# Attention with a mixture of experts: the experts moved between attention units 11 and 12, direct scatter and gather, split v for two pairs, norms and routing inside units

## The edit

The program is written anew with the loops unrolled. The experts run between units 11 and 12. Tokens are scattered from `xn` without staging, four scatters a unit from unit 4 on; results are written in sorted order, and each token gathers its two rows by their positions in units 12 to 19. The sums, the gates (with a sigmoid from exp and reciprocal), and the final norms of three of the four batch rows are put into units. Projections read weights and tokens in place, not copies for each unit. v is computed from split operands for two pairs of heads at a time, half of the keys in each unit. The negated maximum is one instruction, and the scale is folded into the weights of q.

```diff
-            def project_v(u, slot, b, at):
-                w = columns(wqkv_flat, at, P)
-                for jt in range(BT):
-                    last = nc.tensor.matmul(misc[b][:, jt * P:(jt + 1) * P], x_unit[:, slot, jt * P:(jt + 1) * P], w,
-                                            start=True, stop=True)
+            def project_v(c, bank):
+                m, part = c // 2, c % 2
+                b, pairs = 2 * m // PAIRS, slice(2 * m % PAIRS, 2 * m % PAIRS + 2)
+                hi, lo = w_hi[:, pairs, 2, :], w_lo[:, pairs, 2, :]
+                for j in range(2):
+                    at = b * SEQ + (2 * part + j) * P
+                    to = bank[:, j * 2 * P:(j + 1) * 2 * P]
+                    nc.tensor.matmul(to, xT_hi[:, at:at + P], hi, start=True, stop=False)
+                    nc.tensor.matmul(to, xT_hi[:, at:at + P], lo, start=False, stop=False)
+                    last = nc.tensor.matmul(to, xT_lo[:, at:at + P], hi, start=False, stop=True)
+                last.then_inc(v_ready, 1)
...
-                sp.dma_start(w_unit[:, slot].bitcast(F32), w_src.bitcast(F32)).then_inc(unit_loaded[slot], 16)
-                sp.dma_start(x_unit[:, slot, :], x_src).then_inc(unit_loaded[slot], 16)
...
-                nc.vector.reduce_max(row_max[:, kind, its], score[:, its, :], AX_X).then_inc(max_ready, 1)
-                dve.wait_ge(max_ready, n + 1)
-                nc.vector.tensor_scalar(exp_bias[:, kind, its], row_max[:, kind, its], -SCALE, None, ALU.mult)\
+                nc.vector.tensor_reduce(exp_bias[:, kind, its], score[:, its, :], AX_X, ALU.max, negate=True)\
...
+            for u in range(UNITS):
+                n = STEPS * u
+                if u == MOE_AT:
+                    all_experts()
+                scores(n)
+                if u + 1 < UNITS:
...
+                    project(u + 1, 0, first_bank(u), q_ready)
...
+                    project(u + 1, 1, second_bank(u), k_ready)
+                if u >= 1:
+                    transposes(n - 2)
+                scores(n + 1)
...
+                    project_v(u + 2, first_bank(u))
+                if u >= 1:
+                    transposes(n - 1)
+                scores(n + 2)
...
+                if u >= 2:
+                    out_project(u - 2, second_bank(u))
+                transposes(n)
+                scores(n + 3)
+                transposes(n + 1)
...
+                    attend(u - 1, first_bank(u))
+            transposes(STEPS * UNITS - 2)
+            out_project(UNITS - 2, second_bank(UNITS))
+            transposes(STEPS * UNITS - 1)
+            attend(UNITS - 1, first_bank(UNITS))
...
+            def all_experts():
...
+                for i in range(SLOTS):
+                    if i + 1 < SLOTS:
+                        transpose_rows(i + 1)
+                    gate_and_up(i)                      # loads the expert's number
+                    if i >= 1:
+                        transpose_hidden(i - 1)
+                    if i >= 2:
+                        down_product(i - 2)             # loads it again
...
+            for u in range(UNITS):
+                n = STEPS * u
+                normalise(n)
+                move(u, 0)                              # one scatter or gather
+                normalise(n + 1)
+                if u in STATS_AT:                       # 16, 19, 26
+                    last_rstd_of(STATS_AT.index(u))     # waits for VectorE's variance
+                normalise(n + 2)
+                normalise(n + 3)
+                for part in range(1, STEPS):
+                    move(u, part)
+                if u in GATES_AT:                       # 15, 17, 19, 21
+                    gates(GATES_AT.index(u))            # four 128x512 operations
+            last_rstd_of(BATCH - 1)
...
+                copy_probsT(n + 1)                      # VectorE, end of unit u
...
+                for t in (2 * (u - COMBINE_FROM), 2 * (u - COMBINE_FROM) + 1):
+                    if 0 <= t < TILES:
+                        combine(t)
+                inverse(n + 3)
+                if u in GATES_AT:
+                    sigmoid(GATES_AT.index(u))
+                if u in STATS_AT:
+                    last_statistics(STATS_AT.index(u))
+                if u in FINISH_AT:                      # 17, 20, 27
+                    finish(FINISH_AT.index(u))
+            copy_probsT(STEPS * UNITS - 2)
+            add_proj(UNITS - 2)
+            copy_probsT(STEPS * UNITS - 1)
+            add_proj(UNITS - 1)
+            last_statistics(BATCH - 1)
+            finish(BATCH - 1)
...
-            nc.gpsimd.indirect_dma_start(out=results, ... rows_index[:, s:s + 1] ..., in_=result[:, s, :])
+                sp.dma_start(results[i * P:(i + 1) * P, :], result[:, i % RING, :]).then_inc(returned[i % RING], 16)
...
-            sp.dma_start(by_slot[:, s], rows[:, s:s + 1, :].to_broadcast([P, RINGS, ROW])).then_inc(blank_moved, 16)
+                nc.gpsimd.dma_start(by_slot[:, s], rows[:, s:s + 1, :].to_broadcast([P, RINGS, D])).then_inc(blank_moved, 16)
```

More of the change, by code:

```diff
@@ L51 @@
 RINGS = -(-SLOTS // RING)
-ROW = D + 2
 CHUNKS = [128, 128, 96]
 NC = len(CHUNKS)
+V_SLOTS = 3
 A, B = 0, 1
+MOE_AT = 12
+SCATTER_FROM = 4
+GATHER_FROM = MOE_AT
+COMBINE_FROM = GATHER_FROM + 1
+GATES_AT = [COMBINE_FROM + 2 * b + 2 for b in range(BATCH)]
+STATS_AT = [16, 19, 26]
+FINISH_AT = [u + 1 for u in STATS_AT]
 def program(nc, x_in, wqkv_in, wo_in, gamma_in, beta_in, router_in, gate_up_in, down_in, out):
@@ L156, in program @@
+        probsT = sb("probsT", [P, 2, 2, BT, SEQ])
+        even = probsT[:, 0].rearrange("p h j i -> p (h j i)")
+        rows_t = even[:, 0:2 * P].rearrange("p (s t) -> p s t", s=2)
+        hidden_t = even[:, 2 * P:2 * P + 2 * NC * P].rearrange("p (s c t) -> p s c t", s=2, c=NC)
+        result = even[:, 8 * P:8 * P + RING * D].rearrange("p (s d) -> p s d", s=RING)
         attnT = sb("attnT", [P, SEQ])
-        bank = [ctx.enter_context(nc.psum_tensor(f"bank{i}", [P, SEQ], F32)) for i in range(3)]
+        rows = sb("rows", [P, RING, D])
@@ L252, in is_first, with of_group, tokens_of, z_of @@
[L252 to L260, removed]
+        def of_group(t, g):
+            return t[:, g * BT:(g + 1) * BT, :]
+        def tokens_of(b):
+            return slice(b * SEQ, (b + 1) * SEQ)
+        def z_of(b):
+            return z_first[:] if b == 0 else of_group(xn, b)
+        def first_bank(u):
+            return misc[u % 2]
@@ L263, in _, with second_bank, stacks_of, v_chunks_for @@
+        def second_bank(u):
+            return misc[(u + 1) % 2]
+        def stacks_of(u):
+            return 16 * STACK_DMAS * (u // 2 + 1)
+        def v_chunks_for(u):
+            return 2 * (u // 2) + 2
+        block = ctx.enter_context(nc.Block())
         @block.sync
         def _(sp):
[L265 to L270, removed]
@@ L290, in stack_unit @@
+            sp.dma_start(wqkv[:, SPLITS[1]], wqkv_in[:, SPLITS[1]]).then_inc(wqkv_loaded[1], 16)
+            for g in range(2, GROUPS):
+                sp.dma_start(of_group(x, g), of_group(x_in, g)).then_inc(x_loaded[g], 16)
+            def stack_unit(u):
+                slot = u % 2
+                for heads in (((A,), (B,)) if u == 0 else ((A, B),)):
                     for ready, src, stacks in ((q_hi_ready, q_hi, [q_stack[0:DH, slot]]),
@@ new lines, in _ @@
+            stack_unit(0)
+            for u in range(UNITS):
+                if u == MOE_AT:
+                    for g in range(GROUPS):
+                        sp.wait_ge(scattered[g], 16 * BT * CHOICES)
+                    for i in range(RING):
+                        load_rows(i)
+                    for i in range(SLOTS):
+                        if i + RING < SLOTS:
+                            load_rows(i + RING)
+                        if i >= 2:
+                            return_rows(i - 2)
+                    return_rows(SLOTS - 2)
+                    return_rows(SLOTS - 1)
+                load_weights(u)
+                if u + 1 < UNITS:
+                    stack_unit(u + 1)
+                if u in FINISH_AT:
+                    store(FINISH_AT.index(u))
@@ L354, in _ @@
+            store(BATCH - 1)
+            sp.wait_ge(stored, 16 * BATCH)
         @block.gpsimd
@@ new lines, in gather @@
+            def gather(c):
+                t, k = c // CHOICES, c % CHOICES
+                if c == 0:
+                    for s in range(RING):
+                        pool.wait_ge(returned[s], 16 * ((SLOTS - s + RING - 1) // RING))
+                    pool.wait_ge(up_ready, SLOTS)
+                if t >= RING:
+                    pool.wait_ge(combined, t - RING + 1)
+                nc.gpsimd.indirect_dma_start(out=gathered[:, t % RING, k, :], out_offset=None, in_=results,
+                                             in_offset=bass.IndirectOffsetOnAxis(ap=position_int[:, c:c + 1], axis=0),
```

(227 more changed lines are left out.)

957 lines of the change are left out of this document (345 added, 612 removed).

## What the kernel has to compute

```python
x = h                                            # (4, 512, 128), float32
xn = _layernorm(x)
# attention, 16 heads of 64, on xn
q, k, v = (xn @ Wq), (xn @ Wk), (xn @ Wv)        # (b, s, 16, 64)
scores = jnp.einsum('bind,bjnd->bijn', q, k) * SCALE
probs = jax.nn.softmax(scores, axis=2)
attn_vec = jnp.einsum('bijn,bjnd->bind', probs, v).reshape(b, s, H * DH)
s = _layer_norm(xn + attn_vec @ Wo, gamma, beta)
# 8 experts of 352, the best 2 of each token, on xn
probs = jax.nn.softmax(xn @ router_w.T)
top_w, top_idx = jax.lax.top_k(probs, 2)
y = sum over the two: top_w * ((silu(xn @ gate.T) * (xn @ up.T)) @ down.T)
return x + s * _silu(y)
```

## Baseline

| | |
|---|---|
| time, median of 3 runs | 640.59 us (638.99 to 641.08) |
| span of the profiled execution (no other time of that execution is recorded) | 640.2 us |
| TensorE matmul busy | 582.7 us (91%) |
| VectorE busy | 460.6 us (72%) |
| ScalarE busy | 355.7 us (56%) |
| GpSimd busy | 287.6 us (45%) |
| mean granted TensorE clock, share of full | 0.963 |
| chain that ended last, shares | PE 79%, DVE 6%, DMA 4%, sync queue 4%, issue 3% |

### Its profile

One profiled execution on the slowest core, in us unless ns is written; L12 is line 12 of the kernel. 1 busy time (PEld: TensorE's weight loads), 2 busy tenths in 40 slices (PEclk: granted clock), 3 DMA queues, 4 the chain that ended last, 5 costly groups with the idle time before them and its releaser, 6 DMA issues.

```text
span 640.2 us, 13375 instructions
## 1 busy us (share of the span) xinstructions
PE 582.7 (91%) x3352; PEld 421.5 (66%) x3353; DVE 460.6 (72%) x986; ACT 355.7 (56%) x832; POOL 287.6 (45%) x502
## 2 busy tenths in 40 slices
PE   3938899999999999999999999999999989999940
PEld 2826567767777776766777777676677557777730
DVE  6675977777878888787778887778778636666615
ACT  2444566666666666666666666666666533333411
POOL 3121444545445454455544445454554505555532
PEclk9967999999999999999999999999999989999975
DMA  6995356655566666655556666666558512112114
GB/s 230 181 236 136 83 150 152 168 135 139 135 149 154 153 154 154 160 153 135 139 135 152 153 155 154 154 154 156 135 139 201 190 42 54 55 54 54 42 59 162
DMA packets 62096, 88.03 MB, mean 138 GB/s; under 512 B 9488, under 2 KB 26768, under 8 KB 61952
## 3 DMA queue, kind: packets, MB, share of 16 engines
q1 hardware_dynamic: 59808, 83.15, 51.8%
q0 software_dynamic: 2272, 4.69, 2.3%
HBM read 12.30 MB, written 8.40 MB: 32 GB/s over the span
## 4 chain that ended last, share of the span: by engine, by line
PE 79%; DVE 6%; DMA 4%; SPq 4%; issue 3%; ACT 1%; POOL 1%; DVEq 0%; POOLq 0%; ACTq 0%
PE bank L1007 17%; PE score L981 10%; PE score L982 9%; PE bank L995 8%; PE extra L995 8%; PE score L1110 6%; PE bank L1017 4%; PE bank L969 4%; SPq L298 2%; PE bank L921 2%; PE bank L923 2%; PE bank L922 2%; PE extra L1127 2%; PE bank L1117 2%; DMA tokens_t<-tokens_t 1%
## 5 line engine op out<-in xcount | busy, mean ns | idle before, releaser
L395 POOL TENSOR_SCALAR probs<-probs,inv_sum 128x512 f32<-128x512 f32 x256 | 174.0, 691 | 239.3 <-DVE inv_sum L751 237.7
L511 ACT ACTIVATE probs<-score,exp_bias 128x512 f32<-128x512 f32 x256 | 173.4, 683 | 49.9 <-DVE exp_bias L745 49.8
L743 DVE TENSOR_REDUCE row_max<-score 128x2 f32<-128x1024 f32 x128 | 156.6, 1223 | 49.4 <-PE score L982 49.2
L521 ACT ACTIVATE late<-bank 128x512 f32<-128x512 f32 x128 | 76.3, 596 | 87.7 <-PE bank L995 87.6
L1007 PE MATMUL bank<-late,v_unit 128*64 128x512 f32 x512 | 123.8, 605 | 0.0
L981 PE MATMUL score<-k_hi_stack,q_stack 128*128 128x512 f32 x256 | 114.8, 448 | 3.5 <-DMA k_lo_stack<-k_lo 3.3
L982 PE MATMUL score<-k_lo_stack,q_stack 128*128 128x512 f32 x256 | 102.6, 401 | 0.0
L764 DVE COPY late<-extra 128x512 f32<-128x512 f32 x128 | 87.4, 683 | 9.4 <-PE extra L995 9.4
L981 PEld LDWEIGHTS score<-k_hi_stack,q_stack 128*128 128x128 f32 x256 | 49.2, 192 | 59.5 <-ACT probs L511 48.3
L995 PE MATMUL extra<-ident,probs 128*128 128x128 f32 x512 | 77.9, 275 | 5.2 <-DVE late L764 5.2
L995 PE MATMUL bank<-ident,probs 128*128 128x128 f32 x512 | 77.9, 275 | 4.8 <-POOL probs L395 3.6
(11 more groups left out here) (131 smaller groups left out, 792.1 us busy)
## 6 DMA issues: line engine op xcount, KB each, us to landing
k_hi_stack<-k_hi SPq DMA_DIRECT2D x128, 128.0 KB, 2.3
k_lo_stack<-k_lo SPq DMA_DIRECT2D x128, 128.0 KB, 2.3
w_unit<-wqk_split SPq DMA_DIRECT2D x32, 256.0 KB, 2.3
tokens_t<-tokens_t SPq DMA_DIRECT2D x32, 256.0 KB, 2.3
q_stack<-q_hi SPq DMA_DIRECT2D x64, 128.0 KB, 2.3
q_stack<-q_lo SPq DMA_DIRECT2D x64, 128.0 KB, 2.4
sorted_rows<-rows SPq DMA_DIRECT2D x4, 650.0 KB, 10.9
rows<-sorted_rows SPq DMA_DIRECT2D x39, 65.0 KB, 1.8
```

Of the source, the lines that this page charges most:

```text
L395: nc.gpsimd.tensor_scalar(probs[:, kind, it, :], probs[:, kind, it, :], inv_sum[:, kind, it:it + 1], 1.0, ALU.mult, ALU.mult)\
L511: nc.scalar.activation(probs[:, kind, it, :], score[:, it, :], ACT.Exp, bias=exp_bias[:, kind, it:it + 1], scale=SCALE, accum_out=exp_sum[ ...
L521: nc.scalar.activation(probsT[:, slot, kind, :, it * P:(it + 1) * P], tr_bank[0][:].rearrange("p (j i) -> p j i", i=P), ACT.Copy)\
L743: nc.vector.reduce_max(row_max[:, kind, its], score[:, its, :], AX_X).then_inc(max_ready, 1)
```

## A guess before measuring

TensorE was taken to set the pace in the attention units, busy for all 64.00 us of 264 to 328 us. The terms summed as 640 - 8 - 4 - 4 - 11 - 4 + 8 = 617; predicted 616 us, range 598 to 636.

## Measured

The edit cost 3.6% of the run time.

The new kernel takes 663.06 us (median of 4 runs, 662.5 to 664.31) against 640.84 us for the kernel before, measured beside it: a ratio of 1.0356, 95% interval 1.0331 to 1.0381. It is slower by 22 us where 24 us less were forecast, and lies outside the stated range of 598 to 636 us.

A forecast was written before the change was run, and what follows sets the result against it.

The forecast's parts named there:

- start: Before the first units: the late token copy goes and copies and blank fill leave the q/k stacking queue; 8 us off.
- gap ahead of the experts: Between last normalisation and first expert matmul: the gap of 12 us goes, draining and refilling units costs about 8; net -4.
- expert stage: 98 us for 39 tiles: final norms leave its loop, but each tile loads its expert number twice; -4 us.
- tail: After the experts: scattered results, gather, silu and final sums go into units, leaving about 14 us beyond the last softmax; net -11.
- the products with v: Attention units: one v product for two pairs, 24 split matmuls of 256 columns for 32 of 128; -4 us over all.
- crowded units: Units 13 to 27: in-order gates, gathers and norms on GpSimd and VectorE, with a variance wait; +8 us over seven units.
- The strongest way to the other side: Waits break lockstep by 3 us in 15 crowded units, second load adds 0.4 a tile: about 670; slower overall 0.09.

## Afterwards

### Why the prediction was wrong

The prediction was 616 us; the kernel took 663.06. The main cause is that the moved duties met each other and the gathers in units 15 to 21: with nothing changed but the units in which gates and final variances stand, each alone and behind the last gather, the kernel took 643.09 us, 20.0 less. The next is the two loads of the expert's number in each tile, 13.0 us against one load at the tile's head, then the last scatter, which held back the experts, 7.0 us. With these three and the zero fill's place changed together it took 615.65 us.

Term by term, forecast and measured in the profiled spans: start -8 and -1.3, gap ahead of the experts -4 and -1.3, expert stage -4 and +7.4, tail -11 and -4.1, the products with v -4 and -4.4 (21 ordinary spacings), crowded units +8 and +24.6; together -23 and +21. That the kernel with four edits comes out at the forecast number is luck: there the experts and their edges give back 16 us of a forecast 8, the start 5 of 8 and the tail 4 of 11, and the duties cost 5 where 8 were forecast.

*Crowded units, priced at +8 over seven units.* This is the term that failed most: the seven spacings from unit 15 to unit 22 took 126.3 us against 101.7, +24.6. The mechanism was named (GpSimd in order behind a variance that VectorE gives at its unit's end, and gates ahead of the next normalisation), the size was not. Three things were left out. VectorE's reciprocal of 128x512, 3.35 us each time, had no price at all, though it stands between a unit's last work and the next maximum. In unit 17 it is followed by the last sums of a batch row, 9.2 us of VectorE in one piece. In unit 19 it delays the variance, and GpSimd waits 8.41 us for it with two normalisations behind. Moving the gates out of units 17 and 19 alone gave back 12.6 us (650.44), putting GpSimd's wait one unit later alone gave 5.8 (657.29). That a wait for a variance is not dear in itself, unit 26 shows: it too holds a variance, with no gather, gate or reciprocal near it, and the next units follow after 14.3 us. Spread over units of their own, the same duties cost 5 us in all.

The last sums have one more part. Four operations of 128x128 with both tensors in SBUF took 4.91 us while GpSimd ran its gates and 1.1 us with the gate in another unit. The Trainium skill, page "SBUF — State Buffer", section "Who interferes with whom", says that a VectorE instruction with two SBUF inputs contends with a GpSimd instruction that reads SBUF, and that the port pair they contend for is an exclusive lock; the trace agrees, with up to 2.05 us for an operation that takes 0.35 alone.

*Expert stage, -4.* It took 106.4 us against 99.0, +7.4. The prediction saw that each tile loads its number twice and let the norms that left the loop outweigh it. The part without the loads held: with one load at the tile's head the stage takes 92.3 us, 6.7 less than before. The loads were put too low: two of them, each with its address directly ahead of a product, cost 0.29 us of a 2.58 us tile, all of it as a gap ahead of the gate product. TensorE was 97% busy in this stage before (19.35 of 20 us), so a gap there had little idle time to fall into.

*Gap ahead of the experts, -4.* The gap of 12 us before the first expert product was said to go, and draining and refilling the units to cost 8 in its place. Both together cost 10.8 us, so the net is -1.3. The last scatter is why: the program still scattered four times a unit up to the end of unit 11, the last scatter landed at 218.36 us, the rows were read until 220.21, and the first product stood at 222.38, 16 us after that unit's output projection. With five scatters a unit the first product stood 4.4 us earlier, its first tiles ran at the full clock, and the kernel took 656.05 us, 7.0 less. At the other edge the first transposes behind the experts start 7 us after the last expert product.

*Start, -8.* Measured -1.3 at the projection in unit 3, where runs with the same start differ by up to 1.7 us, so the gain is hardly more than none. The late token copy did go, but the zero fill, which had followed the first stacking of q and k, now goes out ahead of it from GpSimd's queue, and the last transfer of the first stack takes 6.31 us to land. The first score product came at 28.67 us, against 24.03 before; with the fill in units 1 and 2 (and three other edits, none of which moves this product alone) it came at 20.28.

*Tail, -11.* The tail was meant to fall to about 14 us behind the last softmax. It is 20.2 us, from the last exponential's end at 641.09 us to the end of the span: 1.6 us for GpSimd's normalisation, 3.7 for the transposes, a projection and their copies, 3.7 for the last product with v, 1.9 for its copy and projection, 4.6 for the sum and the norm, and 4.6 from the issue of the store to the end. Against the 24.3 us that followed the last expert product before, the gain is 4.

*Ordinary units, -4 for v.* Right in kind, and somewhat small: a spacing is 14.3 us against 14.5, which makes about 6 us over 32 units, and six products of v take 0.70 us where the eight before took 0.89. That TensorE sets the pace there held too.

*The strongest way to the other side* named the two largest causes: waits that break the lockstep, and the second load, for about 670 us. Its sum comes to 670 without its last term, half the gain at the start, and to 674 with it; and it had 45 us in 15 crowded units where 24.6 in seven were measured, so its closeness to 663 is in part chance. All slower outcomes had a chance of 0.09, too little for terms of which none had been read from a row at the size of the operations to come.

### What to carry to other kernels

Where in-order engines run in lockstep, price a moved duty by the longest stretch in which an engine serves nobody else, not by its busy time: the same operations cost 26 us over ordinary units when crowded, and 5 us when spread. Write down for each unit what every engine's queue holds between two hand-overs, above all a wait on one engine for another's end-of-unit result, and keep such duties in separate units. On the engine that sets the pace, count the register loads too, and look at what stands directly behind them.

### What the runs showed of the hardware that was not expected

- A VectorE reciprocal of 128x512 in SBUF takes 3.35 us, where a copy of the same size from PSUM takes 0.69 and the addition of a constant in SBUF ahead of it 0.41 (the shortest of four).
- A VectorE operation of 128x128 with two SBUF inputs grew from 0.35 to as much as 2.05 us beside GpSimd's 128x512 operations on SBUF.
- A stall costs more than its length. From 381 to 507 us the granted TensorE clock is 0.93 of 2.4 GHz, where it is 1.00 in the units before the experts. After TensorE's wait of 5.65 us in unit 17 it is 0.50 (1.2 GHz) from 430 to 433 us; the score products that follow the waits in units 17 and 19 start 0.43 us apart, later ones 0.23.
- Two register loads a tile on TensorE, each with a matmul's address worked out directly ahead of the product, made a tile 2.58 us that takes 2.29 with one load at its head. In the matmul rows hardly a wait shows (0.03 us in the chain); the weight loads show it, idle for 12.9 us over 39 tiles ahead of the gate product, against 0.5.
